# A hint for the closing branch at the top of each turn of two loops, on every engine

## The chip, the cores and the metric

The kernel runs on one core of a Trainium2 chip. The core has five engines, each with its own stream of instructions: TensorE (PE in the rows; PEld is its loading of weights), VectorE (DVE), ScalarE (ACT), GpSimd (POOL) and SyncE (SP), which here only starts transfers. Engines wait for one another on semaphores. The metric is the device time of one execution in microseconds (us).

## The reference, cut to what matters

Two layers of a transformer-like network on 8 sequences (B) of 512 tokens with 256 features. Each layer adds an attention part and a feed-forward part to its input:

```python
x = x + _L0_attn_ref(_L0_cond_ref(x, cond_512, ...), ...)      # 16 heads, causal, softmax
x = x + _L0_ffn_ref(_L0_cond2_ref(x, ids, ...), ...)           # 8 experts, 2 per token
x = x + _L1_attn_ref(_L1_cond_ref(x, cond_512, ...), ...)      # attention by random features
x = x + _L1_ffn_ref(_L1_cond2_ref(x, cond_512, ...), ...)      # 8-bit weights
```

## The kernel before

The program has three parts after a setup. The part A computes the first layer up to the choice of experts, one sequence after the other. The part B runs the eight experts as straight code. The part C computes the second layer, two sequences side by side.

Part A is a pipeline over sequences: a call `iteration(b1, b2, b3)` begins sequence b1, does the attention of b2 and ends b3. There are two calls ahead of the loop, six turns of a loop that the engines run at run time (`nc.Fori(1, B - 1)`, so b = 1 to 6), and two calls behind it. Every call ends in a barrier of all engines that clears the semaphores (line 103). Then each engine adds one to its own loop counter and, in a compare-and-branch on line 1394, either jumps back to the loop's first instruction or falls through. The branch is taken five times and falls through once, at the end of the sixth turn. The first turn is entered by running into it from the code ahead. Part C is the same in small: `nc.Fori(0, B // LANES - 1)` on line 1999 has three turns, its branch is taken twice, and a fourth copy of the body (`body(B // LANES - 1, False)`) stands behind the loop.

Within a turn of part A the order on each engine is fixed by a table of slots: 64 units of attention (a head and a block of 128 queries each), with pieces of the two other sequences between them. At the top of a turn PE projects the tokens of b2 (line 824, 32 matmuls, then line 834), ACT copies these results out of PSUM (lines 1074 and 1079), DVE makes features from them (from line 1282 on), and only then can the units start: PE scores (lines 871 and 879), DVE adds biases (1344, 1355), ACT takes exponentials (1039), PE transposes (906) and multiplies by the values (920). DVE also starts a turn with the statistics of b3 (line 1161), whose root ACT takes (998) ahead of its copies. Towards the end come the router of b3 on PE (795, 803), DVE's choice of rows (1271), the scatter of these rows by POOL (715), and the output projection of b2 on PE (967) and DVE (1386).

At the top of a turn of part C PE transposes (line 1725), and then its line 1742 waits for weights that DVE scales (lines 1896 to 1900) when their transfer from memory has landed.

Of the kernel before, what the change touches and what calls it, by code (L numbers as in the profile page):

```python
# [17 lines left out]
B, S, D = 8, 512, 256  # L18
# [47 lines left out]
def program(nc, a, out, scratch_kind="Internal", parts="ABC"):  # L66
# [12 lines left out]
    with top:  # L79
# [40 lines left out]
        if True:  # L120
            l0 = ExitStack()
            with l0:
# [1268 lines left out]
                if "A" in parts:  # L1391
                    iteration(0, None, None)
                    iteration(1, 0, None)
                    with nc.Fori(1, B - 1) as b:
                        iteration(b + 1, b, b - 1)
                    iteration(None, B - 1, B - 2)
                    iteration(None, None, B - 1)
# [120 lines left out]
        if "C" in parts:  # L1518
            layer1(nc, a, out, bank, ident, sb_in, Sems, chain_of, x1_d, gate_d, y_d, prow_d, wdec_d, PR, R1, n1)
# [10 lines left out]
def layer1(nc, a, out, bank, ident, sb_in, Sems, chain_of, x1_d, gate_d, y_d, prow_d, wdec_d, PR, R1, n1):  # L1530
# [3 lines left out]
    with l1:  # L1534
# [19 lines left out]
        LANES = 2  # L1554
# [22 lines left out]
        def in_stages(s, program):  # L1577

            live = [program(n, lane_bufs[n], lambda name, n=n: s(f"{name}_{n}")) for n in range(LANES)]
            due = [next(g) for g in live]
            for stage in range(STAGES):
                for n, g in enumerate(live):
                    while due[n] is not None and due[n] <= stage:
                        due[n] = next(g, None)
            assert due == [None] * LANES
# [407 lines left out]
                        in_stages(s, lane)  # L1996
                s.clear()

        with nc.Fori(0, B // LANES - 1) as b2:
            body(b2, True)  # L2000
        body(B // LANES - 1, False)

# [120 lines left out]
```

How the kernel before makes its waits and increments, by code:

```python
            def settle():  # L114
                eng.wait_ge(sem, n[0])
# [83 lines left out]
                            @block.sync  # L199
# [13 lines left out]
                                                  (obcol, "obcol"), (sel, "sel"), (tri, "tri"), (negb, "negb"), (identb, "identb"), (bvcol, "bvcol")):  # L213
                                    sp.dma_start(dst[:], a[name]).then_inc(s("load4"), 16)
                                sp.dma_start(iota[:], spread(a["iota"], 0, P)).then_inc(s("load4"), 16)
                                sp.dma_start(spare[:].rearrange("p k t -> p (k t)"), a["spare"]).then_inc(s("load4"), 16)
                                sp.dma_start(sign[:], spread(a["sign"], 0, P)).then_inc(s("load4"), 16)
                                sp.wait_ge(s("zero_ok"), 1)
                                for e in range(E):
                                    sp.dma_start(buf_d[e * ROWS:(e + 1) * ROWS].rearrange("(t p) d -> p t d", p=P), spread(zero[:], 1, ST))\
                                        .then_inc(s("zeroed"), 16)
                                sp.wait_ge(s("drow_ok"), 1)
                                sp.dma_start(prow_d[:, 0:D], drow[:]).then_inc(s("stored"), 16)
                                sp.wait_ge(s("dguo_ok"), 1)
                                sp.dma_start(prow_d[:, D:3 * D + 2 * M], dguo[:]).then_inc(s("stored"), 16)
                                sp.wait_ge(s("brow_ok"), 1)
                                sp.dma_start(prow_d[:, 3 * D + 2 * M:], brow[:]).then_inc(s("stored"), 16)
```

## Time and profile before

| | us |
|---|---|
| median of 3 runs | 2724.48 |
| lowest and highest of them | 2714.54 and 2725.84 |
| the profiled execution's own time | 2714.43 |
| its span, first to last instruction | 2712.4 |
| part A's loop, six turns | 337.8 to 1524.0, 197.0 to 198.2 each |
| part C's loop, three turns | 2132.3 to 2569.4, 150.5, 143.3 and 143.3 |

A time in brackets is how long the engine sat idle before the instruction, and behind the arrow stands what ended that; "issue" means that it waited for nothing that the profile shows.

### The profile page before, as it was taken

The page shows a single profiled execution, that of the slowest core. Times are in us where ns is not written, and L with a number is a line of the kernel's source. Part 1 is how long each engine was busy: PE and PEld are TensorE (multiplying, and loading weights), DVE is VectorE, ACT ScalarE, POOL GpSimd, SP SyncE. Part 2 cuts the span into 40 slices and gives each one's busy share as a digit, 9 for nine tenths or more (in the row PEclk, how much of TensorE's full clock was granted, in tenths as well). Part 3 has the DMA queues.
Part 4 walks back from the last instruction along what each step waited for, and adds up shares of the span by engine and source line. Part 5 has one row for each costly group of instructions (what it writes and reads, how often), then busy time and mean ns, then how long its engine had stood idle before and what let it go on. Part 6 is the DMA issues. An engine that isn't in the chain of part 4 may idle for free. (4 is left out here: it accounts for less than half of the span.)

```text
span 2712.4 us, 33502 instructions
## 1 busy us (share of the span) xinstructions
PE 2108.4 (78%) x11774; PEld 1338.9 (49%) x11774; DVE 1455.8 (54%) x3626; ACT 1024.5 (38%) x2535; POOL 854.1 (31%) x585
## 2 busy tenths in 40 slices
PE   6437879779778878878778798349999496969697
PEld 5215545445444444545445455237777254535454
DVE  2357687577587587577678545220110245464635
ACT  2015545345445345355345355112222241515142
POOL 0253345245354354354254311310000332232311
PEclk9568979779878878878878888669999787979889
DMA  6100020120110200200200200222221301020200
GB/s 239 41 18 1 1 88 1 34 71 1 46 58 1 76 29 1 81 24 1 81 24 1 71 24 15 72 101 105 101 78 44 111 25 56 12 68 0 80 0 16
DMA packets 62592, 128.54 MB, mean 47 GB/s; under 512 B 14564, under 2 KB 39258, under 8 KB 60130
## 3 DMA queue, kind: packets, MB, share of 16 engines
q1 hardware_dynamic: 46570, 76.19, 8.1%
q0 software_dynamic: 15872, 50.35, 6.3%
q8 instruction: 95, 1.56, 0.2%
q14 instruction: 55, 0.45, 0.1%
HBM read 97.04 MB, written 29.46 MB: 47 GB/s over the span
## 5 line engine op out<-in xcount | busy, mean ns | idle before, releaser
L1039 ACT ACTIVATE att_buf<-att_buf,nmin 128x384 f32<-128x384 f32 (+3 forms) x512 | 287.4, 561 | 500.5 <-DVE nmin L1355 500.2
L879 PE MATMUL bank<-kk,qT 32*128 32x512 f32 (+2 forms) x1024 | 321.3, 651 | 86.1 <-DVE nmin L1355 85.4
L706 POOL TENSOR_TENSOR big<-ex_at,kx 128x2048 f32<-128x2048 f32 x64 | 236.0, 3711 | 202.9 <-DVE xt_na L1149 131.9
L906 PE MATMUL bank<-ident,att_buf 128*128 128x128 f32 x1280 | 230.2, 317 | 15.9 <-ACT att_buf L1047 15.0
L652 POOL TENSOR_TENSOR big<-kx 128x1280 f32<-128x1280 f32 x64 | 163.3, 2570 | 211.7 <-ACT kx L978 149.3
L920 PE MATMUL bank<-att_buf,vp 128*32 128x128 f32 x2560 | 218.6, 308 | 0.0
L1047 ACT COPY att_buf<-bank 128x384 f32<-128x384 f32 (+3 forms) x512 | 208.6, 408 | 17.9 <-PE bank L920 16.8
L1344 DVE TENSOR_TENSOR att_buf<-bank,wdiag 128x128 f32<-128x128 f32 x384 | 92.9, 283 | 181.8 <-PE bank L884 180.5
L879 PEld LDWEIGHTS bank<-kk,qT 32*128 32x128 f32 x1024 | 109.4, 213 | 160.0 <-DVE nmin L1355 108.3
L906 PEld LDWEIGHTS bank<-ident,att_buf 128*128 128x128 f32 x1280 | 170.3, 165 | 27.2 <-ACT att_buf L1039 21.7
L715 POOL DMA_INDIRECT buf_d<-nB,sidx x64 | 62.6, 977 | 323.4 <-DVE sidx L1271 306.3
L920 PEld LDWEIGHTS bank<-att_buf,vp 128*32 128x32 f32 x2560 | 135.7, 121 | 56.9 <-issue 46.9
L1488 ACT ACTIVATE hid<-bank,eb 128x320 f32<-128x320 f32 x128 | 67.5, 527 | 240.2 <-PE bank L1463 240.2
L1149 DVE TENSOR_REDUCE xt_na<-big 128x64 f32<-128x1024 f32 x128 | 151.8, 1209 | 11.0 <-POOL big L706 10.2
L1705 POOL TENSOR_SCALAR kf<-kf 128x512 f32<-128x512 f32 x40 | 67.4, 1684 | 256.1 <-ACT kf L1870 255.2
L1463 PE MATMUL bank<-eb,ew 128*128 128x320 f32 x512 | 141.3, 437 | 1.7 <-DVE eb L1498 1.7
L1475 PE MATMUL bank<-ew,hid 128*128 128x256 f32 x640 | 139.6, 379 | 0.6 <-ACT hid L1488 0.6
L1355 DVE CUSTOM_DVE_ANT_0 att_buf<-bank,att_buf 128x128 f32<-128x128 f32 (+3 forms) x320 | 137.5, 444 | 0.0
L1475 PEld LDWEIGHTS bank<-ew,hid 128*128 128x128 f32 x640 | 121.0, 190 | 17.2 <-ACT hid L1488 1.1
L775 PE MATMUL bank<-cat,wint 128*128 128x512 f32 x256 | 123.3, 618 | 0.7 <-ACT cat L1004 0.7
L1463 PEld LDWEIGHTS bank<-eb,ew 128*128 128x128 f32 x512 | 98.4, 192 | 42.6 <-DVE eb L1498 2.1
L824 PE MATMUL bank<-wvl,cT 128*128 128x448 f32 (+1 forms) x256 | 76.3, 464 | 49.0 <-issue 40.6
(342 smaller groups left out, 3970.1 us busy)
## 6 DMA issues: line engine op xcount, KB each, us to landing
ew<-in_eW SPq DMA_DIRECT2D x16, 1024.0 KB, 8.0
buf_d<-zero SPq DMA_DIRECT2D x8, 640.0 KB, 7.8
er<-buf_d SPq DMA_DIRECT2D x8, 640.0 KB, 4.3
y_d<-yy SPq DMA_DIRECT2D x8, 640.0 KB, 9.2
xt_na<-in_xT SPq DMA_DIRECT2D x8, 512.0 KB, 3.5
nA<-in_xN SPq DMA_DIRECT2D x8, 512.0 KB, 3.5
x_d<-x SPq DMA_DIRECT2D x8, 512.0 KB, 3.6
kf<-x_d SPq DMA_DIRECT2D x8, 512.0 KB, 3.2
```

The source lines that it names most:

```text
L652: pool.tensor_tensor(prod[:, lo:hi], spread(kx[:, t, 0:D], 1, hi - lo), spread(kx[:, t, DH * lo:DH * lo + D], 1, hi - lo, DH), ALU.mult)\
L706: pool.tensor_tensor(pv[:, c * P:(c + 1) * P, :].rearrange("p (h d) o -> p o h d", d=DH), spread(ex[:, t, :, 8 * c:8 * c + 8], 3, DH), spr ...
L775: mm = pe.matmul(bank[SIDE[o]][:], wint[:, order[n], o * P:(o + 1) * P], cat[:, n, :], start=(n == 0), stop=(n == 7))
L879: pe.matmul(bank[u % 2][:, 0:n], qT[r:r + 32, g, i * P:(i + 1) * P], kk[r:r + 32, g, T * i * P:T * i * P + n], start=True, stop=False)
L906: mm = pe.transpose(bank[3 + u % 2][:, j * P:(j + 1) * P], pr[:, u % NPR, j * P:(j + 1) * P], ident[:])
L920: mm = pe.matmul(bank[5][r:r + 32, i * P:(i + 1) * P], vp[:, j, p, DH * c:DH * c + 2 * DH], prT[:, (u + x) % 3, j * P:(j + 1) * P], start= ...
L1039: act.activation(pr[:, u % NPR, 0:n], pr[:, u % NPR, 0:n], ACT.Exp, scale=-1.0, bias=nmin[:, u % 4:u % 4 + 1], accum_out=rsum[:, i, h:h + ...
L1047: act.copy(prT[:, u % 3, 0:n], bank[3 + u % 2][:, 0:n]).then_inc(s("prT_ok"), 1)
L1149: dve.tensor_reduce(nA1[:, t, c * w:(c + 1) * w], pv[:, c * w:(c + 1) * w, :], X, ALU.add).then_inc(s("pv_used"), 1)
L1355: dve.tensor_tensor_reduce(dst if x else tiled(dst), lg[:, 0:n] if x else tiled(lg[:, 0:n]), add, 1.0, LARGE, ALU.add, ALU.min, nmin[:, (u ...
L1463: mm = pe.matmul(bank[n % 4][:, 0:W], ew1[:, k % 2, m, o * P:(o + 1) * P], eb[:, k % 2, m, c * W:(c + 1) * W], start=(m == 0), stop=(m == ...
L1475: mm = pe.matmul(bank[4 + n % 4][:, 0:D], hid[:, m, t * P:(t + 1) * P], ew2[:, k % 2, m, :], start=(m == 0), stop=(m == KH - 1))
```

## The change

```diff
                 if "A" in parts:
                     iteration(0, None, None)
                     iteration(1, 0, None)
-                    with nc.Fori(1, B - 1) as b:
+                    with nc.Fori(1, B - 1, hint_back_edge=True) as b:
                         iteration(b + 1, b, b - 1)
                     iteration(None, B - 1, B - 2)
                     iteration(None, None, B - 1)
...
-        with nc.Fori(0, B // LANES - 1) as b2:
+        with nc.Fori(0, B // LANES - 1, hint_back_edge=True) as b2:
             body(b2, True)
         body(B // LANES - 1, False)
```

On PE, at the top of part A's loop (the row of line 824 is the first work of a turn):

```order
 L602 UNCONDITIONAL_BRANCH
 L1394 UNCONDITIONAL_BRANCH
+L1394 BRANCH_PREFETCH_HINT
 L723 UNCONDITIONAL_BRANCH
 L824 MATMUL bank<-wvl,cT 128x448 x2
```

```order
 L602 UNCONDITIONAL_BRANCH
 L1394 UNCONDITIONAL_BRANCH
+L1394 BRANCH_PREFETCH_HINT
 L1101 UNCONDITIONAL_BRANCH
 L1161 BN_STATS stat<-x 128x6 x4
```

DVE's turn moves by one place as well. ACT, POOL and SP get the same instruction at the same place, and all five get one at the top of part C's loop.

## Rows read from the trace of the kernel before

**Rows 1.** The page's head and its first part: busy time, share, instructions.

```profile
span 2712.4 us, 33502 instructions
...
PE 2108.4 (78%) x11774; PEld 1338.9 (49%) x11774; DVE 1455.8 (54%) x3626; ACT 1024.5 (38%) x2535; POOL 854.1 (31%) x585
```

**Rows 2.** Windows: first, second, sixth turn of part A, second of C.

```profile
core 0: us, PE busy (x) PEld busy (x) DVE busy (x) ACT busy (x) POOL busy (x), PEclk, DMA share, GB/s
337.80:534.80 197.00, 161.75 (x958) 98.86 (x958) 140.46 (x369) 92.21 (x255) 85.54 (x55) 0.84 0.12 36
534.80:732.20 197.40, 158.43 (x958) 95.20 (x958) 140.86 (x369) 92.38 (x255) 84.96 (x55) 0.85 0.12 36
...
1325.80:1524.00 198.20, 159.15 (x958) 96.20 (x958) 140.60 (x369) 92.46 (x256) 85.18 (x57) 0.84 0.11 36
...
2282.80:2426.10 143.30, 114.70 (x656) 68.13 (x656) 74.29 (x132) 49.81 (x82) 42.74 (x34) 0.88 0.13 38
```

**Rows 3.** One line, 1394: ns min/median/max, first and last start.

```profile
L1394 ACTq COMPARE_BRANCH  x6: 40/45/45, 534.7 to 1523.9; - x6
...
L1394 DVEq COMPARE_BRANCH  x6: 59/72/72, 534.8 to 1523.9; - x6
L1394 PEldq COMPARE_BRANCH  x6: 79/3588/3970, 534.9 to 1524.0; - x6
```

**Rows 4.** The same for line 1999, part C's closing branch.

```profile
L1999 PEldq COMPARE_BRANCH  x3: 76/229/233, 2282.8 to 2569.4; - x3
```

**Rows 5.** Who waited for whom: us in total, times, longest.

```profile
PE bank L824 <- issue: 40.6, 5, 8.4
...
DVE stat L1161 <- issue: 32.9, 5, 6.7
...
PE bank L1742 <- DVE wup L1900: 13.5, 4, 3.8
...
DVE wdn L1896 <- DMA wde<-wdec_d: 44.1, 8, 10.6
```

**Rows 6.** Transfers of instructions in part A's second turn: packets, MB, share.

```profile
q8 instruction: 10, 0.16, 0.3%
```

**Rows 7.** Timeline of PE and of DVE, top of the first turn.

```profile
337.89 8.01 PE L824 MATMUL bank<-wvl,cT 128*128 128x448 f32 x32 [2.04 <-POOL cT L639]
...
346.82 2.37 DVE L1282 TENSOR_TENSOR qT<-kx 128x384 f32<-128x384 f32 x6 [2.10 <-ACT kx L1079]
```

**Rows 8.** The same at the top of the second turn.

```profile
538.88 9.57 PE L824 MATMUL bank<-wvl,cT 128*128 128x448 f32 x32 [8.40 <-issue]
...
549.37 2.38 DVE L1282 TENSOR_TENSOR qT<-kx 128x384 f32<-128x384 f32 x6 [6.21 <-ACT kx L1079]
```

**Rows 9.** The same behind the loop, after the branch that fell through.

```profile
1524.12 10.15 PE L824 MATMUL bank<-wvl,cT 128*128 128x448 f32 x32 [4.61 <-POOL cT L639]
...
1524.01 1.41 DVE L1161 BATCH_NORM_STATS2 stat<-x 128x6 f32<-128x256 f32 x4 [3.77 <-PEq L103]
...
1535.19 2.37 DVE L1282 TENSOR_TENSOR qT<-kx 128x384 f32<-128x384 f32 x6 [7.40 <-ACT kx L1079]
```

**Rows 10.** Windows: PE's clock at the tops of rows 8, 9 and 7.

```profile
535.00:542.00 7.00, 3.12 (x4) 1.50 (x5) 3.97 (x17) 1.58 (x2) 1.04 (x6) 0.52 0.50 157
...
1521.80:1528.50 6.70, 4.38 (x9) 2.71 (x10) 3.40 (x14) 1.83 (x3) 2.23 (x7) 0.50 0.22 80
337.90:347.00 9.10, 9.10 (x35) 5.50 (x36) 5.45 (x21) 4.52 (x18) 4.03 (x8) 1.00 0.55 173
```

**Rows 11.** Windows late in the first and in the second turn.

```profile
467.00:501.00 34.00, 28.84 (x136) 19.52 (x134) 24.13 (x45) 11.58 (x34) 11.06 (x3) 0.50 0.00 1
668.00:702.00 34.00, 28.26 (x168) 17.82 (x168) 28.43 (x65) 14.66 (x45) 11.08 (x3) 0.71 0.00 1
```

**Rows 12.** Timeline of ACT late in the first, then in the second turn.

```profile
467.01 0.57 ACT L1056 COPY gb<-bank 8x512 f32<-8x512 f32 x1
...
502.35 0.40 ACT L1039 ACTIVATE att_buf<-att_buf,nmin 128x128 f32<-128x128 f32 x1 [0.94 <-DVE nmin L1355]
...
669.32 0.57 ACT L1056 COPY gb<-bank 8x512 f32<-8x512 f32 x1
...
699.38 0.40 ACT L1039 ACTIVATE att_buf<-att_buf,nmin 128x128 f32<-128x128 f32 x1 [0.29 <-DVE nmin L1355]
```

## The prediction

> **What bounds the kernel now.** The page first [rows 1]: PE is busy for 78% of the span and DVE for 54%, so time is likely to be set on PE and in the chains through it. A hint for a branch can only matter at the loops' ends, so I cut the span into turns [rows 2]. Part A's six turns last 197.0 to 198.2 us, part C's later ones 143.3.
>
> Next I asked for the closing branches themselves. On line 1394 the branch of ACT takes 45 ns and that of DVE 72, but PE's takes a median of 3.59 us, with 0.08 us for the fastest of six [rows 3]. The fastest is the one that falls through, so the five taken ones cost PE about 3.6 us each. On line 1999 PE's taken branch costs 0.23 us, and the one that falls through 0.08 [rows 4]. The same instruction on the same engine thus has a dear and a cheap form. What differs is the body: part A's turn is long, and 10 transfers of instructions, 16 KB each, run in its second turn [rows 6]. I read the 3.6 us as PE waiting for the loop's first instructions to be brought in again.
>
> The view of waits says the same from behind the branch [rows 5]. PE's first work of a turn, line 824, waited for nothing visible five times, 8.1 us each (the barrier is in that). DVE's first, line 1161, did so five times too, 6.6 us each: its branch is short, but what follows it is late. ACT does not have this.
>
> Does the stall sit on the path? The tops of three turns answer it. I take DVE's line 1282 as the mark, since the units of attention cannot start before it, and it waits for ACT's copies of PE's line 824. The first turn is entered at 337.8 and has the mark at 346.82, 9.0 us later [rows 7]. The second starts at 534.9 and has it at 549.37, 14.5 us later [rows 8]. Behind the loop, after the branch that fell through at 1524.0, it stands at 1535.19, 11.2 us later [rows 9]. In all three DVE waits there for ACT, and ACT for PE, so what delays PE delays the units one for one. [...]
>
> **The change part by part.** *The fetch at PE's taken branch.* If the hint brings the target in ahead, a taken branch of part A should cost what it costs in part C: 3.59 - 0.23 = 3.36 us less. A second way to the number is the top behind the loop, which has no stall and the low clock, as I expect here: 14.5 - 11.2 = 3.3 us, less the 0.15 between a taken and a fallen-through branch [rows 4], 3.15. I take 3.3. Five times gives 16.5 us. With the clock at 1.00 at the top too, it would be the whole 5.5 us, 27.5 in all; I don't take it, since PE still stands idle through the barrier for about as long as before rows 9's start (4.61 us), and there the clock was low.
>
> [...]
>
> *DVE's fetch.* DVE would start its line 1161 about 2.8 us earlier (6.6 us of idle time [rows 5] against 3.77 behind the loop [rows 9]). It adds nothing to the sum, as it runs beside PE's line 824. But it is needed: ACT takes the root from DVE's statistics ahead of its copies, and with DVE late by 2.8 us the gain of PE would mostly wait there.
>
> *Part C's loop.* There is no stall to remove (0.23 us). A fetch lost at its end would find cover: PE's line 1742 waits 13.5 us in four turns, 3.4 each, for DVE's weights, and DVE for their transfer, up to 10.6 us [rows 5]. I cost it at nothing; without that cover it would be one stall of 3.6 us.
>
> [...]
>
> *What happens to a head start later in the turn.* Here the first turn is a warning. It had the missing stall's 5.5 us in hand, and at ACT's line 1056 it still has 5.2: 467.01 - 337.8 = 129.2 us into the turn, against 669.32 - 534.9 = 134.4. But at one exponential 35 us later it stands at 502.35 - 337.8 = 164.5 us, against 699.38 - 534.9 = 164.5: nothing is left [rows 12]. Between the two the clock was 0.50 throughout in the first turn and 0.71 on the mean in the second, and PE got 136 matmuls done in 34 us instead of 168 [rows 11]. Work and order are the same in both; how soon the clock comes back differs. [...] The five hinted turns may each keep their 3.3 us, or lose up to 5.2 there; the two of the three runs that lie 10 us above the profiled one look like two such turns more. I take it that the hinted turns keep their gain as the other five kept their time.
>
> *Sum.* 5 x 3.3 = 16.5 less 0.45 gives 16.05 us. Against the profiled execution's own 2714.43 that is 2698.4. That execution lies 10 us below the median of the runs, and nothing in the change touches what parts them, so I place the forecast against the median: 2724.48 - 16.05 = 2708.4.
>
> **The rivals.**
> *The clock takes it.* The hint works, and the head starts end as in the first turn. Each turn that falls into the long low stretch loses 5.2 us; with two to three of five, 16.05 - 13 leaves 3 us: 2721, and from 2713 up in this case. For it: rows 11 and 12. Against: five of six turns did not.
>
> [...]
>
> **How the numbers follow.** Forecast (11 to 22 us gained) 0.47; the clock takes most (0 to 11 us) 0.22; no effect 0.17; clock up at the top 0.06; slower 0.08. 0.5% is 13.6 us, and about what a measurement of this kernel can tell from no change, with runs that spread over 11 us. Faster by more than that: 0.41 of the forecast's 0.47, and the 0.06, so 0.47. Within: 0.06 + 0.22 + 0.17 = 0.45. Slower: 0.08. The range starts below the 2697 of the full 5.5 us, with half of the 10 us between the median and the low run, at 2692, and ends at 2727, where no effect meets the highest run; the slow case and tails of the others lie outside.
>
> **What would show it.** PE's branch on line 1394 at 0.2 to 0.3 us in the five taken cases; PE's idle time before line 824 near 4.8 us instead of 8.1, DVE's before line 1161 near 3.9 instead of 6.6; the mark at line 1282 about 11.2 us into a turn; turns of about 194 us; part C's turns unchanged. I am wrong if the branch stays at 3.6 us, if the mark moves and the turn's length doesn't (then rows 11's stretch at 0.50 must be longer), or if idle time "issue" appears within turns.

## The result, and the profile after

The changed kernel takes 2714.11 us, the median of 20 runs (2692.26 to 2727.64), beside 2724.51 for 20 runs of the kernel before on the same chip (2711.61 to 2740.39). The ratio is 0.9947, with an interval from 0.9923 to 0.9971: 14.4 us less, between 8 and 21 (the two medians differ by 10.4). That is 0.53%, just past the 0.5% that the prediction called measurable, and the interval reaches to both sides of that line. The range of 2692 to 2727 holds the median.

The profiled execution took 2712.01 us, 2.4 less than the one before. The page's head and its first part:

```profile
span 2708.2 us, 33547 instructions
...
PE 2108.2 (78%) x11774; PEld 1332.4 (49%) x11774; DVE 1441.8 (53%) x3626; ACT 1025.0 (38%) x2535; POOL 858.1 (32%) x585
```

The instructions grew by the 45 hints (five engines, nine turns) and the work is the same. Against [rows 1], 2708.2 is 4.2 us less, much less than 14.4, so the first question is whether the loop gained at all. Windows over part A's first, second and sixth turn and part C's second (time in each, then as in [rows 2]):

```profile
340.30:537.40 197.10, 161.88 (x958) 98.88 (x958) 139.16 (x369) 92.38 (x255) 85.72 (x55) 0.84 0.11 36
537.40:731.50 194.10, 158.85 (x958) 95.41 (x958) 139.12 (x369) 92.49 (x255) 85.92 (x55) 0.85 0.12 37
1314.90:1509.50 194.60, 159.38 (x958) 96.14 (x958) 138.99 (x369) 92.39 (x255) 86.01 (x55) 0.84 0.12 37
2270.40:2417.60 147.20, 114.69 (x656) 66.50 (x656) 72.38 (x132) 49.81 (x82) 42.80 (x34) 0.89 0.13 37
```

It did. The first turn, which no taken branch precedes, has its 197.1 us as before; each later turn has 194 to 195. From barrier to barrier (line 103) turns 2 to 6 last 194.04, 194.35, 194.61, 194.45 and 194.68, together 972.1, where they lasted 197.40, 197.70, 198.07, 197.80 and 198.15, together 989.1. That is 17.0 us, 3.4 for each taken branch. The branches, by the two lines (ns min/median/max, first and last start):

```profile
L1394 PEldq BRANCH_PREFETCH_HINT  x6: 31/31/41, 340.3 to 1315.3; - x6
...
L1394 DVEq COMPARE_BRANCH  x6: 59/72/89, 537.4 to 1509.6; - x6
L1394 PEldq COMPARE_BRANCH  x6: 88/341/393, 537.5 to 1509.6; - x6
...
L1999 PEldq COMPARE_BRANCH  x3: 87/223/234, 2270.4 to 2564.1; - x3
```

PE's branch fell from a median of 3588 ns [rows 3] to 341. The smallest, 88 ns, is still the one that falls through. The hint runs in all six turns, the last one too, where the branch falls through: its last start on PE is 1315.3, and the sixth turn is entered at 1314.9. It takes a median of 36 ns on POOL, 39 on DVE and 31 on ACT, SP and PE; what it tells an engine no record shows. Part C's stays as it was [rows 4]. Behind the branches, the view of waits (us in total, times, longest):

```profile
PE bank L824 <- POOL cT L639: 33.2, 8, 5.0
...
DVE stat L1161 <- PEq L103: 29.3, 8, 4.1
...
PE bank L1742 <- DVE wup L1900: 13.8, 4, 4.2
```

The two rows "issue" of [rows 5], five times 8.1 us on PE and 6.6 on DVE, are gone. All eight calls now wait for something that can be named, POOL's memory set and the barrier itself. Other rows "issue" are new within part A's turns, which the prediction named as a sign of being wrong. They are the same idle time under another name. The largest of them on DVE, in the kernel before and then in this one:

```profile
DVE cat L1331 <- PE bank L935: 30.4, 8, 3.9
...
DVE cat L1331 <- issue: 23.0, 6, 3.8
```

In turns 3 to 6 line 1331 is idle for 15.4 us in either kernel. The timeline at the top of the second turn, entered at PE's branch at 537.5, and behind the loop, entered at 1509.6:

```profile
537.92 1.41 DVE L1161 BATCH_NORM_STATS2 stat<-x 128x6 f32<-128x256 f32 x4 [4.09 <-PEq L103]
538.04 9.61 PE L824 MATMUL bank<-wvl,cT 128*128 128x448 f32 x32 [4.95 <-POOL cT L639]
...
548.57 2.38 DVE L1282 TENSOR_TENSOR qT<-kx 128x384 f32<-128x384 f32 x6 [3.92 <-issue]
...
1509.66 1.41 DVE L1161 BATCH_NORM_STATS2 stat<-x 128x6 f32<-128x256 f32 x4 [3.80 <-PEq L103]
1509.78 10.12 PE L824 MATMUL bank<-wvl,cT 128*128 128x448 f32 x32 [4.65 <-POOL cT L639]
...
1520.82 2.36 DVE L1282 TENSOR_TENSOR qT<-kx 128x384 f32<-128x384 f32 x6 [6.04 <-ACT kx L1079]
```

PE starts line 824 0.5 us into the turn instead of 4.0, takes as long for it (9.61 us, 9.57 in [rows 8]), and the mark at line 1282 comes 11.1 us into the turn, 11.1 to 11.4 in all five, where [rows 8] have 14.5. The "issue" at the mark is no stall either: in every turn of both kernels line 1282 starts 0.10 us behind the end of ACT's last copy (line 1079). A hinted turn now opens like the call behind the loop, where the mark stands at 11.2 as in [rows 9].

Late in the second turn, the windows that answer to [rows 10] and [rows 11]:

```profile
537.40:544.40 7.00, 6.36 (x18) 3.62 (x19) 5.12 (x20) 2.96 (x10) 2.33 (x8) 0.76 0.51 172
667.10:701.10 34.00, 28.11 (x166) 17.83 (x166) 28.47 (x64) 14.81 (x45) 11.09 (x3) 0.71 0.00 0
```

The late stretch has its 0.71 and 166 matmuls in 34 us, as before; it only comes 3.4 us sooner in the turn. The 0.76, where [rows 10] have 0.52, is no clock that stays up at the top: PE begins 3.5 us sooner, so that more of the window lies behind the clock's rise. Read us by us, it is 0.50 in the first us of line 824 (538 to 539 here, 538.8 to 539.8 before) and 1.00 later in that line (from 542, and from 542.8), in both kernels.

So 17.0 us were gained, and the profiled execution shows 2.4. Laid out between the barriers, the rest went so: ahead of the loop +2.5 us, the first turn +0.2, the two calls behind the loop +3.7, part B +1.2, part C +5.2, which is 12.8 in all, and a last 1.8 lies behind the span (2712.01 - 2708.2 = 3.8, before 2714.43 - 2712.4 = 2.0). The 12.8 are not the hint's, as far as the runs can tell: the second call, ahead of any hint, takes about 151, 154 or 158 us over the fourteen profiled executions told of here; the first call behind the loop takes 174.7 us in four others with the hint in part A and 177.7 to 178.8 in four without it; part C takes 573 to 587 us in the seven without a hint in its loop and 575 to 598 in the seven with one. These last overlap so widely that a small share of the hint in part C can't be told. Its second and third turns, 143.4 and 143.3 us in the kernel before, last 147.2 and 146.6 here. The 1.8 us are another matter, and the third set of experiments is about them.

### The profile page after: what moved, and what is told of

Read it like the earlier page. It is cut to its first block and busy times, and to the rows that moved or that the text cites. A ratio compares the mean times of both kernels' runs of the same rounds, so it can differ in the third digit from the quotient of the medians.

```text
span 2708.2 us, 33547 instructions
## 1 busy us (share of the span) xinstructions
PE 2108.2 (78%) x11774; PEld 1332.4 (49%) x11774; DVE 1441.8 (53%) x3626; ACT 1025.0 (38%) x2535; POOL 858.1 (32%) x585
## 3 DMA queue, kind: packets, MB, share of 16 engines
q8 instruction: 91, 1.49, 0.2%
## 5 line engine op out<-in xcount | busy, mean ns | idle before, releaser
L906 PE MATMUL bank<-ident,att_buf 128*128 128x128 f32 x1280 | 233.2, 320 | 12.1 <-ACT att_buf L1047 11.4
L1149 DVE TENSOR_REDUCE xt_na<-big 128x64 f32<-128x1024 f32 x128 | 151.8, 1209 | 11.1 <-POOL big L706 10.2
L1355 DVE CUSTOM_DVE_ANT_1 att_buf<-bank,att_buf 128x512 f32<-128x512 f32 (+2 forms) x192 | 105.2, 548 | 0.1
```

Of the source, the lines that this page charges most:

```text
L906: mm = pe.transpose(bank[3 + u % 2][:, j * P:(j + 1) * P], pr[:, u % NPR, j * P:(j + 1) * P], ident[:])
L1149: dve.tensor_reduce(nA1[:, t, c * w:(c + 1) * w], pv[:, c * w:(c + 1) * w, :], X, ALU.add).then_inc(s("pv_used"), 1)
L1355: dve.tensor_tensor_reduce(dst if x else tiled(dst), lg[:, 0:n] if x else tiled(lg[:, 0:n]), add, 1.0, LARGE, ALU.add, ALU.min, nmin[:, (u ...
```

## The experiments

The expectations name the theory (the hint brings the branch's target in while the turn runs) and its rivals. Where a hint on single engines was wanted, the loop construct was written out as `turns`, which is the same but for the engines named:

```python
marks = {e: nc.engines[e].mark_branch_hint_location() for e in engines if e.name in hints}
for e in engines:
    if e.name in drains: nc.engines[e].drain()
yield nc.snap(registers, min_val=start, max_val=end - 1)          # the body, with its barrier
marks |= {e: nc.engines[e].mark_branch_hint_location() for e in engines if e.name in late}
nc.regs_alu(registers, registers, 1, op=mybir.AluOpType.add)
for e in engines:
    branch = nc.engines[e].br_lt(registers, end, on_true=top, on_false=behind)
    if e in marks: branch.branch_hint(marks[e])
```

In it the closing branch has the line 2020 and a late hint the line 2017.

### Which loop

**Part A's loop alone.**

```diff
-with nc.Fori(1, B - 1) as b:
+with nc.Fori(1, B - 1, hint_back_edge=True) as b:
```

> The hint on part A's loop alone, on every engine. If the whole gain is the fetch at part A's taken branches, PE's branch on line 1394 stays at 0.34 to 0.39 us, turns two to six of part A take 194.0 to 194.7 us each (972 for the five, against 989 before), and the time is 14 us below before, ratio 0.991 to 0.998. If part C's hint had a share, the ratio moves towards 1, or below 0.991. Part C's turns: 143 to 144 each if the hint there made them longer in the changed kernel's profile (147.2 and 146.6), either value if PE's clock did.

2700.07 us (11 runs) beside 2722.18 (34 runs of the kernel before on that chip), ratio 0.993 (0.9907 to 0.9953). Turns 2 to 6 take 972.0 us, to 0.1 us those of the full change. Part C's second and third turns last 146.2 and 147.0 without a hint there, so it is not the hint that makes them longer than 143.

**Part C's loop alone.**

```diff
-with nc.Fori(0, B // LANES - 1) as b2:
+with nc.Fori(0, B // LANES - 1, hint_back_edge=True) as b2:
```

> The hint on part C's loop alone, on every engine. Theory: part A as before (branch 3.3 to 4.0 us, turns 197.0 to 198.2), PE's branch on line 1999 at 0.23 us as before, ratio 1.000 within 0.003. Rival, that the hint makes part C's turns longer by 3.3 to 3.8 us each: its second and third turns near 147 us and the time 7 to 10 us above before, ratio 1.003 to 1.004.

2725.99 us (12 runs), ratio 1.0019 (0.9997 to 1.004). PE's branch on line 1394 takes 3.3 to 4.0 us again and the turns 197.4 to 198.2. Part C's second and third turns last 156.2 and 146.5; with the hint on PE and DVE in part A alone, told of below, they last 158.5 and 146.2, so no cost of the hint can be read from them. The gain is part A's alone. But the time of an execution beyond its span is 3.7 to 3.8 us in all 12 runs, where the kernel before has 1.8 to 2.1 in 34, and the run above without part C's hint 1.7 to 1.8.

### The hint or its place

**A drain in the hint's place, both loops and all engines**, which would show whether any sequencer instruction at the top shifts things.

```diff
+with turns(nc, 1, B - 1, drains=("PE", "DVE", "Activation", "Pool", "SP")) as b:
...
+with turns(nc, 0, B // LANES - 1, drains=("PE", "DVE", "Activation", "Pool", "SP")) as b2:
```

> No hint, but one more instruction of every engine's sequencer (a drain) at the same places, in both loops. Theory, the hint itself does it: PE's branch on line 2018 or 2020 stays at 3.3 to 4.0 us in part A, turns 197.4 to 198.3, ratio 1.000 within 0.004. Rival, the code only had to be shifted by one place against the blocks in which it is fetched: branch near 0.3 us, turns near 194, ratio 0.994.

2720.51 us (10 runs), ratio 1.0 (0.9979 to 1.0022). PE's taken branch takes 3.5 to 3.8 us and the turns 197.4 to 198.0: it is the hint.

**The hint late**: the same hint on all engines of part A's loop, behind the body's barrier, just ahead of the branch.

```diff
+with turns(nc, 1, B - 1, late=("PE", "DVE", "Activation", "Pool", "SP")) as b:
```

> Part A's hint stands at the end of the turn, right ahead of the counter's addition and the branch, behind the barrier, on every engine; none in part C. Theory, the hint needs a lead of some 3 us: PE's branch still takes over 3 us and turns are 197 to 198 us, ratio 0.998 to 1.003. Rival, the hint works through what it tells the branch (the place in the turn does not matter): branch near 0.35 us and turns near 194.

2720.05 us (10 runs), ratio 0.9996 (0.9975 to 1.0017). PE's hint and its branch, by line:

```profile
L2017 PEldq BRANCH_PREFETCH_HINT  x6: 36/36/45, 536.7 to 1525.9; - x6
...
L2020 PEldq COMPARE_BRANCH  x6: 80/3667/3884, 536.9 to 1526.1; - x6
```

With some 0.2 us between the two the branch costs its full 3.67 us. So the rival fails: a hint 0.2 us ahead of the branch does not make it cheap, one a whole turn ahead does (0.34 us). What lies between was not measured.

What it changes by then can be seen in the transfers of instructions. In the kernel before, two of 16 KB start at the top of the second turn (queue, then packets, MB, share, 534.9 to 542):

```profile
q8 instruction: 2, 0.03, 2.2%
```

The first starts 1.0 us after PE's branch began, and the branch ends 1.4 us after that transfer's end. In all 45 taken branches of the nine profiled executions without PE's hint at the top, a late one included, there are these two, and the branch ends 1.3 to 1.5 us behind the first of them: I read it as PE waiting for that one. In the 25 with PE's hint there only one starts, when the branch is already over. No other is added in the turn, and the second turn's last one starts 11.4 us ahead of its closing barrier in both kernels. Where the branch falls through it is the other way round. The kernel before has no such transfer in the 7 us behind that branch, and the changed kernel has one (1509 to 1514), for which PE does not stop:

```profile
q8 instruction: 1, 0.02, 1.8%
```

This fits a hint that lets the last transfer of a turn bring the loop's first instructions instead of the code behind the loop. That is my reading; no record says what a transfer holds.

### Which engine

**PE alone, part A's loop.**

```diff
+with turns(nc, 1, B - 1, hints=("PE",)) as b:
```

> The hint on part A's loop for PE alone. PE's branch falls to 0.34 to 0.39 us; DVE's line 1161 stays late by 2.8 us. The prediction said that DVE's hint is needed too, because ACT takes the root from DVE's statistics ahead of its copies, and that most of PE's gain would wait there: mark at line 1282 near 14 us into the turn, turns near 197. Rival, from the changed kernel's trace, in which ACT's first copy starts 4.6 us into the turn: with the root at 4.7 to 5.0 the copies start at 5.1, catch up, and the mark stands at 11.4 to 11.9, turns at 194.0 to 195.2.

The turns take 194.06, 194.35, 194.61, 194.50 and 194.66 us, 972.2 together: the whole gain. One execution took 2707.76 us. The timeline at its second turn's top, entered at PE's branch at 538.1, with two of line 1074's copies:

```profile
538.65 9.65 PE L824 MATMUL bank<-wvl,cT 128*128 128x448 f32 x32 [4.88 <-POOL cT L639]
541.02 1.41 DVE L1161 BATCH_NORM_STATS2 stat<-x 128x6 f32<-128x256 f32 x4 [6.52 <-issue]
542.87 0.30 ACT L998 ACTIVATE mv<-mv,eps_ln 128x4 f32<-128x4 f32 x1 [3.33 <-DVE mv L1164]
543.08 0.35 ACT L1074 COPY vp<-bank 128x256 f32<-128x256 f32 x1
544.43 0.37 ACT L1074 COPY vp<-bank 128x256 f32<-128x256 f32 x1 [0.61 <-PE bank L824]
...
549.21 0.98 DVE L1282 TENSOR_TENSOR qT<-kx 128x384 f32<-128x384 f32 x2 [2.96 <-issue]
```

DVE is as late as before, 2.9 us behind PE's branch, and ACT's root at line 998 with it. But ACT's first copy of PE's results stands 5.0 us into the turn instead of 4.3 in the full change, and the second waits for PE again, 6.3 us into the turn in both: the copies are paced by line 824, which takes 9.65 us, and have caught up. The mark is 11.1 us into the turn, 11.1 to 11.4 in all five. That is the rival's case, and the prediction's claim that DVE's hint is needed fails.

**DVE alone, part A's loop.**

```diff
+with turns(nc, 1, B - 1, hints=("DVE",)) as b:
```

> The hint on part A's loop for DVE alone. Theory: PE's branch stays at 3.3 to 4.0 us and sets the path; DVE's line 1161 starts 0.4 us into the turn, but the mark at line 1282 stays at 14.5 to 14.9 and turns two to six at 197.4 to 198.2. Rival, DVE's fetch is what bounds: mark near 11.5 and turns near 194.5.

Nothing is gained: 197.32, 197.85, 197.93, 198.00 and 197.97 us, and 2726.03 for one execution. The same view, where the turn is entered at 543.1:

```profile
543.47 1.41 DVE L1161 BATCH_NORM_STATS2 stat<-x 128x6 f32<-128x256 f32 x4 [4.09 <-PEq L103]
546.57 9.81 PE L824 MATMUL bank<-wvl,cT 128*128 128x448 f32 x32 [7.92 <-issue]
...
557.30 2.12 DVE L1282 TENSOR_TENSOR qT<-kx 128x384 f32<-128x384 f32 x5 [7.36 <-ACT kx L1079]
```

DVE is on time and the mark is not, at 14.2 us (14.2 to 14.8 in the five turns). The transfers of instructions in the second turn (queue, then packets, MB, share) tell whose they are. With DVE's hint alone:

```profile
q8 instruction: 10, 0.16, 0.4%
```

With PE's alone:

```profile
q8 instruction: 9, 0.15, 0.3%
q14 instruction: 5, 0.04, 0.1%
```

The kernel before has the 10 of [rows 6] and also five of 8 KB on the queue q14. PE's hint takes one 16 KB transfer out of a turn, DVE's takes out all five of 8 KB; the full change has 9 and none. For DVE, then, the hint does not only bring a target in sooner: with it q14 has no transfer in any of the turns 2 to 6.

**PE and DVE, part A's loop.**

```diff
+with turns(nc, 1, B - 1, hints=("PE", "DVE")) as b:
```

> The hint on part A's loop for PE and DVE alone, none on ACT, POOL and SP, none in part C. Theory: as with all five engines in part A, 972 us for turns two to six, ratio 0.990 to 0.996. Rival, the three other hints matter: turns over 195.

2704.32 us (12 runs) beside 2724.13 (23 runs of the kernel before on that chip), ratio 0.9922 (0.9901 to 0.9944); turns 2 to 6 take 972.1 us. The hints of ACT, POOL and SP add nothing in part A.

**The full change again, on the same chip** (its diff stands ahead of the prediction).

> The changed kernel once more, on the same chip as the kernel with the hint on PE and DVE in part A alone. Its five turns 972 us. If part C's hints cost only what lies behind the span (3.8 us there against 1.8), its median is 2 us above that of the other; if they lengthen part C's turns too, 7 to 14 us above.

2705.34 us (12 runs), ratio 0.9942 (0.9915 to 0.9969). Its time beyond the span is 3.7 to 4.0 us, that of PE and DVE alone 1.8 to 2.1. The medians differ by 1.0 us, less than the intervals can tell; the 1.9 us beyond the span can be read in every run. The five turns of its profiled execution take 975.5 us instead of 972, since it has one turn that the prediction spoke of, the fourth. Windows of it with its late stretch, then of the fifth with its own:

```profile
925.68:1124.73 199.05, 163.52 (x958) 99.75 (x958) 139.22 (x369) 92.27 (x255) 85.55 (x55) 0.83 0.12 36
1055.70:1089.70 34.00, 28.80 (x130) 19.33 (x132) 24.17 (x48) 11.58 (x35) 11.06 (x3) 0.52 0.00 0
1124.73:1318.37 193.64, 158.62 (x958) 95.19 (x958) 139.28 (x369) 92.39 (x255) 85.45 (x55) 0.86 0.12 37
1254.70:1288.70 34.00, 28.37 (x168) 17.93 (x170) 28.45 (x63) 14.52 (x46) 11.08 (x3) 0.70 0.00 0
```

With the clock at 0.52 instead of 0.70, PE gets 130 matmuls done in 34 us instead of 168, as in [rows 11], and the turn is 4.4 us longer than the 194.6 that the same turn has in the other runs.

### Who pays behind the span

Four runs with the hint in part C's loop on one engine each (SP and POOL together), part A's loop as before, one execution of each:

```diff
+with turns(nc, 0, B // LANES - 1, hints=("PE",)) as b2:              # then "DVE"; "Activation"; "SP", "Pool"
```

**PE.**

> The hint in part C's loop on PE alone, part A's loop as before. Read is the time of the execution beyond its span: 1.8 to 2.1 us in every run without a hint in part C, 3.7 to 4.1 in every one with it on all engines. Theory: one engine's hint costs it, because the target that it brings in behind the loop's last turn takes the place of code that the end of the program needs; PE's stream is the longest, so if it is PE, 3.7 to 4.1 us here. Rival: it needs another engine's hint, then 1.8 to 2.1. Part A's turns 197 to 198 us in both.

**DVE.**

> The hint in part C's loop on DVE alone. Time beyond the span 3.7 to 4.1 us if DVE's hint is what costs it, 1.8 to 2.1 if not, 2.5 to 3.3 if the engines share the cost. Part A's turns 197 to 198 us.

**ACT.**

> The hint in part C's loop on ACT alone. Time beyond the span 3.7 to 4.1 us if ACT's hint is what costs it, 1.8 to 2.1 if not, 2.5 to 3.3 if the engines share the cost. Part A's turns 197 to 198 us.

**SP and POOL.**

> The hint in part C's loop on SP and POOL alone, whose streams are short. Time beyond the span 1.8 to 2.1 us if a longer stream's hint is what costs it; 3.7 to 4.1 if it is one of these two. If all four of these runs stay at 1.8 to 2.1, the cost needs several engines' hints together.

| hint in part C's loop on | time, us | span, us | beyond the span |
|---|---|---|---|
| PE | 2720.80 | 2718.8 | 2.0 |
| DVE | 2736.88 | 2734.9 | 2.0 |
| ACT | 2724.54 | 2720.8 | 3.7 |
| SP and POOL | 2733.25 | 2731.4 | 1.9 |
| none (the kernel before) | 2717.58 | 2715.6 | 2.0 |

It is ACT's hint alone, and not PE's as the theory had it. The transfers in the 6 us behind the end of the span, in the run with ACT's:

```profile
q14 instruction: 2, 0.02, 1.0%
```

With PE's:

```profile
q14 instruction: 1, 0.01, 0.6%
```

After the last instruction of the kernel 8 KB more of instructions are brought in, and with ACT's hint in part C twice 8 KB, 2.1 us apart. It is a transfer moved rather than one added: over the whole execution q14 brings 62 times 8 KB with and without ACT's hint. In part C's first turn it has five in the kernel before and four with ACT's hint; the one some 40 us into the turn is missing, as in the changed kernel. Whose instructions it holds no record says. The times themselves, 2721 to 2737, are single executions and say nothing on the hint. They show something else, since their part A has no hint: with DVE's and with ACT's, the fifth turn fell into the long low clock. Windows of it, DVE's:

```profile
1133.10:1335.50 202.40, 164.25 (x958) 100.13 (x958) 138.84 (x369) 92.47 (x255) 85.19 (x55) 0.82 0.12 35
```

And ACT's:

```profile
1132.90:1335.10 202.20, 164.19 (x958) 100.18 (x958) 138.83 (x369) 92.35 (x255) 85.22 (x55) 0.82 0.11 35
```

## Why the prediction was right, and where not

**PE's fetch: right.** The forecast was 3.3 us for each of five taken branches, 16.5; it was 3.4, 17.0. Both of its ways to the number came true: the branch fell by 3.25 us to 0.34, near part C's 0.23, and the mark to 11.1 to 11.4. (The second way compares two tops with granted clocks of 0.52 and 0.50 [rows 10]. The 3.59 is the median of six, with the fall-through among them; the five taken ones have 3.65 on the mean.) It is shown by the drains, which gain nothing, by the hint on PE alone, which gains everything, and by the transfer behind whose end the branch ends each time. In part C's second and third turns, where the branch is cheap, no instructions are transferred at all. What the prediction had not seen is the one transfer more behind the loop.

**The hint itself: nearly right.** It was taken at 0.05 us. Its row takes 31 ns on PE, and 0.08 to 0.09 us pass from its start to the next instruction's; that is contained in the 17.0.

**DVE's fetch: wrong.** The prediction said that DVE's hint is needed, since the gain of PE would "mostly wait there". PE's hint alone gives 972.2 us, PE's and DVE's 972.1. DVE's lateness (2.5 us at the second turn's top, where 2.8 was forecast), and with it ACT's root at line 998, is hidden by PE's 9.6 us at line 824. I had followed the order on ACT (the root stands ahead of the copies) and had not compared the two durations: with PE's hint alone the root is done 5.1 us into the turn, and in the full change, where the root is no hindrance, the first copy starts at 4.3.

**Part C's loop: one cost missed.** In the loop nothing changed that could be seen, as forecast. Behind it ACT's hint costs 1.9 us after the span, which the sum had at nothing. So a hint did not matter at the loops' ends only, as the prediction had set out from. The bound it kept, one stall of 3.6 us, is large enough for it, but stood for a stall of PE in the loop.

**The last turn: right on the path.** The sum had nothing for this turn, which was my estimate. The hint, which is given here too, does cost a stop behind the branch that falls through, on DVE. Its timeline behind the loop in the changed kernel:

```profile
1509.66 1.41 DVE L1161 BATCH_NORM_STATS2 stat<-x 128x6 f32<-128x256 f32 x4 [3.80 <-PEq L103]
1511.10 0.18 DVE L1164 BATCH_NORM_AGGREGATE mv<-stat 128x2 f32<-128x6 f32 x1
1512.48 0.31 DVE L1164 BATCH_NORM_AGGREGATE mv<-stat 128x2 f32<-128x6 f32 x3 [1.19 <-issue]
```

DVE stops for 1.19 us in the middle of line 1164 and waits for nothing that can be seen. I read it as a fetch, which is not shown. With DVE's hint alone it stops there for 1.49 us; before, and with PE's hint alone, the four instructions follow one another. PE's line 824 hides this too, and the mark is at 11.2 as before. PE's own extra transfer there costs it nothing.

**The clock: too much was read from one turn.** From [rows 11, 12] the prediction read the first turn as one whose head start was taken by the low clock. The unhinted turns of 202.2 and 202.4 us show that the long low stretch comes to turns without a head start as well, and costs them 4.4 us more than the usual 197.9, of which the next turn gives back 0.8 to 1.0. The hinted turn of 199.05 is 3.3 us shorter than these. So the stretch is a loss by itself, and in the one hinted turn that had it the gain of the branch was kept. It came once in 25 hinted turns of the five profiled executions with PE's hint in part A, and twice in 45 of the nine without. The first turn, which has the head start, had it in all fourteen (a granted clock of 0.50 or 0.51 late in the turn, 197.0 to 197.4 us); whether the head start is the cause was not tested. Nor need it be two such turns that put two of the prediction's three runs 10 us higher: between executions the second call alone varies by 7 us and part C by 25.

**The other rivals.** That the hint does nothing falls with the first point, the clock staying up at the top with the 9.61 us of line 824 (8.01 in [rows 7], at the clock of 1.00 in [rows 10]). Of the slower case, straight code that comes late, nothing shows within the turns; DVE's 1.19 us behind the loop and ACT's 1.9 us behind the program may be of its kind.

**The sum.** 17.0 gained less 1.9 is 15.1 us, beside the forecast's 16.05 and the 14.4 (8 to 21) of the runs. The median of 2714.11 lies 6 us above the forecast; single runs spread over 35 us.

The version that this points to, the hint in part A's loop alone, was run in two forms: on all engines 0.993, on PE and DVE 0.9922. Both beat the kernel before; that they beat the changed kernel by the 1.9 us is read from the time beyond the span, not from the medians.

## What to carry to other kernels

Ask the trace for the closing branch of each loop on each engine: a taken branch of microseconds beside one of 0.2 us, with a transfer of instructions that ends 1.3 to 1.5 us before it does, I read here as a wait for a fetch. A hint at the top of the turn brought the branch to 0.34 us, and that shortened the turn by 3.4 us because the engine that stalled is the one that paces the turn's start. Where the branch was already cheap the hint gained nothing and cost 1.9 us at the program's end. Before calling a second late engine necessary, compare its lateness with the work that it would have to wait for anyway.

## What the hardware showed beyond that

- The hint needs a lead. With 0.2 us (0.35 once) the branch costs 3.67 us, with a turn of 194 us 0.34. What lies between was not measured.
- PE's hint changes transfers of 16 KB on q8, DVE's and ACT's such of 8 KB on q14. DVE's hint takes out five transfers in a turn, not only the first, behind whose end DVE's line 1161 starts by 1.4 to 1.7 us in all 45 taken turns without DVE's hint at the top, and no row here says why.
- The same hint falls through cheaply on PE (88 ns, line 824 at once, one transfer of 16 KB more) and costs DVE a stop of 1.2 to 1.5 us behind part A's loop, and ACT 1.9 us behind the whole program after part C's.
